# Two PSUM banks for every item of a transformer front, and a new order of four engine queues

## The edit

Every item has two PSUM banks of its own for the whole front: scores and x, then the transposes in the first of them and the keys and queries in the second. The first two items' values go to banks 0 and 2. The fourth item takes banks 4 and 5, and its `sc` waits for the copies of the small key and value products (`kv`) in bank 4 in place of the first item's normalisation; it stands ahead of `pt` 1 in the queue. Waits that guarded the shared banks go, and queries wait for their item's key copies. The first bias product `sb` moves ahead of the first scores. All queues are laid out anew; the front has 2 fillers in its list where it had 9, and the rest has 6 where it had 8, with 5 of the 6 at its end. The arithmetic is the same.

```diff
--- before.py
+++ after.py
@@ -120,35 +120,35 @@
 PT_AT = XW + P
 NORM_W = [D, D, D, D, D >> 1, D >> 2, D >> 2, D >> 3]
 
-ORDER_PE = [("sw", 0), ("fill", 2), ("sc", 0), ("sb", 0), ("sc", 1), ("mix", 0), ("kv", 0), ("sc", 2), ("pt", 0),
-            ("x1", 0), ("fill", 4), ("fill", 1), ("fill", 1), ("pt", 1), ("fill", 1), ("x1", 1), ("nt", 0),
-            ("sc", 3), ("pt", 2), ("kp", 0), ("nt", 1), ("qp", 0), ("x1", 2), ("kp", 1), ("pt", 3), ("vp", 0),
-            ("x1", 3), ("qp", 1), ("nt", 2), ("vp", 1), ("nt", 3), ("kp", 2), ("kp", 3)]
-ORDER_DVE = [("sw", 0), ("st0", 0), ("sb", 0), ("mix", 0), ("as", 0), ("st0", 1), ("pn", 0), ("st0", 2), ("as", 1),
-             ("st1", 0), ("pn", 1), ("no", 0), ("as", 2), ("st1", 1), ("pn", 2), ("no", 1), ("st0", 3), ("as", 3),
-             ("pn", 3), ("st1", 2), ("no", 2), ("vo", 0), ("st1", 3), ("no", 3), ("vo", 1)]
-ORDER_ACT = [("sw", 0), ("ex", 0), ("pt", 0), ("ex", 1), ("pt", 1), ("kv", 0), ("no", 0), ("ex", 2), ("nt", 0),
-             ("no", 1), ("pt", 2), ("nt", 1), ("kh", 0), ("ex", 3), ("kh", 1), ("pt", 3), ("qh", 0), ("no", 2),
-             ("qh", 1), ("nt", 2), ("no", 3), ("nt", 3), ("kh", 2), ("kh", 3)]
-
-
-ORDER_POOL = [("r0", 0), ("r0", 1), ("r0", 2), ("r1", 0), ("r1", 1), ("r0", 3), ("r1", 2), ("r1", 3)]
-LOOP_PE = [("sc", 0), ("fill", 1), ("vp", 2), ("vp", 3), ("tu", 0), ("sc", 1), ("tu", 1), ("rr", 0), ("pv", 0),
-           ("tu", 2), ("sc", 2), ("fill", 1), ("tu", 3), ("rr", 1), ("op", 0), ("pv", 1), ("tu", 4), ("sc", 3),
-           ("rr", 2), ("tu", 5), ("zT", 0), ("pv", 2), ("tu", 6), ("e", 0, 0), ("tu", 7), ("rr", 3), ("e", 0, 1),
-           ("op", 1), ("pv", 3), ("tt", 0, 0), ("oz", 1), ("wf", 1), ("tp", 0, 0), ("zT", 1), ("tt", 0, 1),
-           ("e", 1, 0), ("tp", 0, 1), ("fill", 1), ("e", 1, 1), ("tt", 1, 0), ("wo", 0), ("tt", 1, 1), ("tp", 1, 0),
-           ("tp", 1, 1), ("fill", 1), ("uT", 0), ("wo", 1), ("ff", 0), ("uT", 1), ("fill", 2), ("ff", 1),
-           ("fill", 1), ("fill", 1)]
-LOOP_DVE = [("mx", 0), ("mx", 1), ("vo", 2), ("rc", 0), ("tu", 0), ("vo", 3), ("mx", 2), ("tu", 1), ("mx", 3),
-            ("rc", 1), ("at", 0), ("tu", 2), ("mx", 4), ("tu", 3), ("mx", 5), ("op", 0), ("rc", 2), ("at", 1),
-            ("tu", 4), ("mx", 6), ("tu", 5), ("mx", 7), ("tu", 6), ("rc", 3), ("at", 2), ("e", 0, 0), ("tu", 7),
-            ("e", 0, 1), ("at", 3), ("op", 1), ("e", 1, 0), ("n1", 0), ("e", 1, 1), ("wo", 0), ("wf", 0), ("n1", 1),
+ORDER_PE = [("sw", 0), ("sb", 0), ("sc", 0), ("mix", 0), ("sc", 1), ("sc", 2), ("kv", 0), ("pt", 0), ("x1", 0),
+            ("fill", 1), ("fill", 1), ("sc", 3), ("pt", 1), ("nt", 0), ("x1", 1), ("pt", 2), ("vp", 0), ("kp", 0),
+            ("x1", 2), ("nt", 1), ("qp", 0), ("pt", 3), ("kp", 1), ("nt", 2), ("x1", 3), ("qp", 1), ("vp", 1),
+            ("nt", 3), ("kp", 2), ("kp", 3)]
+ORDER_DVE = [("sw", 0), ("sb", 0), ("st0", 0), ("mix", 0), ("as", 0), ("st0", 1), ("pn", 0), ("st0", 2), ("as", 1),
+             ("st1", 0), ("pn", 1), ("as", 2), ("no", 0), ("st0", 3), ("pn", 2), ("as", 3), ("st1", 1), ("pn", 3),
+             ("no", 1), ("st1", 2), ("no", 2), ("st1", 3), ("no", 3), ("vo", 0), ("vo", 1)]
+ORDER_ACT = [("sw", 0), ("ex", 0), ("kv", 0), ("pt", 0), ("ex", 1), ("pt", 1), ("no", 0), ("ex", 2), ("nt", 0),
+             ("ex", 3), ("pt", 2), ("no", 1), ("kh", 0), ("nt", 1), ("pt", 3), ("no", 2), ("kh", 1), ("qh", 0),
+             ("nt", 2), ("qh", 1), ("no", 3), ("nt", 3), ("kh", 2), ("kh", 3)]
+
+
+ORDER_POOL = [("r0", 0), ("r0", 1), ("r0", 2), ("r1", 0), ("r0", 3), ("r1", 1), ("r1", 2), ("r1", 3)]
+LOOP_PE = [("sc", 0), ("vp", 2), ("vp", 3), ("tu", 0), ("sc", 1), ("tu", 1), ("rr", 0), ("pv", 0), ("tu", 2),
+           ("sc", 2), ("tu", 3), ("rr", 1), ("pv", 1), ("op", 0), ("tu", 4), ("sc", 3), ("tu", 5), ("rr", 2),
+           ("zT", 0), ("pv", 2), ("e", 0, 0), ("tu", 6), ("rr", 3), ("e", 0, 1), ("tu", 7), ("tt", 0, 0), ("op", 1),
+           ("pv", 3), ("tt", 0, 1), ("oz", 1), ("tp", 0, 0), ("tp", 0, 1), ("zT", 1), ("e", 1, 0), ("e", 1, 1),
+           ("wo", 0), ("tt", 1, 0), ("wf", 1), ("tt", 1, 1), ("tp", 1, 0), ("tp", 1, 1), ("wo", 1), ("uT", 0),
+           ("fill", 1), ("uT", 1), ("ff", 0), ("ff", 1), ("fill", 1), ("fill", 1), ("fill", 1), ("fill", 1),
+           ("fill", 1)]
+LOOP_DVE = [("mx", 0), ("mx", 1), ("vo", 2), ("tu", 0), ("rc", 0), ("vo", 3), ("mx", 2), ("tu", 1), ("mx", 3),
+            ("rc", 1), ("at", 0), ("tu", 2), ("mx", 4), ("tu", 3), ("mx", 5), ("at", 1), ("rc", 2), ("tu", 4),
+            ("op", 0), ("mx", 6), ("tu", 5), ("mx", 7), ("at", 2), ("rc", 3), ("e", 0, 0), ("tu", 6), ("e", 0, 1),
+            ("tu", 7), ("at", 3), ("op", 1), ("n1", 0), ("e", 1, 0), ("e", 1, 1), ("n1", 1), ("wo", 0), ("wf", 0),
             ("wo", 1), ("ff", 0), ("ff", 1)]
 LOOP_ACT = [("ex", 0), ("ex", 1), ("tu", 0), ("tu", 1), ("rr", 0), ("ex", 2), ("ex", 3), ("tu", 2), ("tu", 3),
-            ("rr", 1), ("ex", 4), ("ex", 5), ("tu", 4), ("tu", 5), ("rr", 2), ("zT", 0), ("ex", 6), ("ex", 7),
-            ("tu", 6), ("rr", 3), ("tu", 7), ("e", 0, 0), ("tt", 0, 0), ("e", 0, 1), ("zT", 1), ("tt", 0, 1),
-            ("e", 1, 0), ("wo", 0), ("e", 1, 1), ("tt", 1, 0), ("tt", 1, 1), ("wo", 1), ("uT", 0), ("uT", 1)]
+            ("rr", 1), ("ex", 4), ("ex", 5), ("tu", 4), ("tu", 5), ("rr", 2), ("ex", 6), ("zT", 0), ("ex", 7),
+            ("tu", 6), ("e", 0, 0), ("tu", 7), ("tt", 0, 0), ("rr", 3), ("e", 0, 1), ("tt", 0, 1), ("zT", 1),
+            ("wo", 0), ("e", 1, 0), ("e", 1, 1), ("tt", 1, 0), ("tt", 1, 1), ("wo", 1), ("uT", 0), ("uT", 1)]
 
 
 def two_layers(nc, t, out):
@@ -303,16 +303,14 @@
         SW_BANK = 6
         SB_BANK = 5
         KV_BANK = 4
-        KEY_BANK = [5, 5, 5, 2]
-        NORM_BANK = 4
-        VALUE_BANK = [3, 6, 7, 6]
+        VALUE_BANK = [0, 2, 6, 7]
         MIX_BANK = 5
         CENTRE_BANK = 5
-        Q_BANK = 2
+        TURN_BANK = 5
         FILL_BANK = 6
         PV_BANK = 6
         TILE_BANK = [7, 4]
-        X_BANKS = [0, 2, 6, 0]
+        X_BANKS = [0, 2, 6, 4]
 
         def s_banks(t):
             return slice(2 * (t % 2), 2 * (t % 2) + 2)
@@ -500,6 +498,8 @@
                     dve.tensor_scalar(ve[:, i], mv[:, IT * i:IT * i + IT, 1], EPS, None, ALU.add).then_inc(ve_done, 1)
                 elif name == "as":
                     dve.wait_ge(rs_done, i + 1)
+                    if i == 0:
+                        dve.wait_ge(sb_sb, 1)
                     for j in range(IT):
                         dve.scalar_tensor_tensor(out=sc[:, i, j, :], in0=PS[:, x_bank(i, j), P:P + NK],
                                                  scalar=rstd[:, i, j:j + 1], in1=score_b[:, :], op0=ALU.mult,
@@ -685,23 +685,23 @@
                         act.wait_ge(ld_cols, 16)
                     for lo, hi in wide(i * IW, (i + 1) * IW):
                         a = wide_at(lo)
-                        act.activation(nT1[:, a:a + hi - lo], PS[:, NORM_BANK, IW:IW + hi - lo], ACT.Identity,
+                        act.activation(nT1[:, a:a + hi - lo], PS[:, x_bank(i, 0), IW:IW + hi - lo], ACT.Identity,
                                        scale=norm_w[:, 1:2], bias=norm_b[:, 1:2])
                     for w, lo, hi in runs(i * IW, (i + 1) * IW):
-                        last = act.activation(nT0[0:w, lo:hi], PS[0:w, NORM_BANK, lo - i * IW:hi - i * IW], ACT.Identity,
+                        last = act.activation(nT0[0:w, lo:hi], PS[0:w, x_bank(i, 0), lo - i * IW:hi - i * IW], ACT.Identity,
                                               scale=norm_w[0:w, 0:1], bias=norm_b[0:w, 0:1])
                     last.then_inc(nT_sb, 1)
                 elif name == "kh":
                     act.wait_ge(k_ps, i + 1)
                     for j in range(C):
-                        act.activation(kT[:, j, item(i)], PS[:, KEY_BANK[i], j * IW:(j + 1) * IW], ACT.Identity,
+                        act.activation(kT[:, j, item(i)], PS[:, x_bank(i, 1), j * IW:(j + 1) * IW], ACT.Identity,
                                        bias=k_b[:, i * TURNS // ITEMS, j:j + 1]).then_inc(k_sb, 1)
                 elif name == "qh":
                     act.wait_ge(q_ps, i + 1)
                     act.wait_ge(qb_ready, 1)
                     for j in range(C):
                         at = slice(Q_AT[j], Q_AT[j] + Q_COLS[j])
-                        act.activation(qT[:, i, at], PS[:, Q_BANK, at], ACT.Identity, bias=q_bs[:, i, j:j + 1],
+                        act.activation(qT[:, i, at], PS[:, x_bank(i, 1), at], ACT.Identity, bias=q_bs[:, i, j:j + 1],
                                        scale=SCALE0).then_inc(q_sb, 1)
                 elif name == "kv":
                     act.wait_ge(val_ps, 1)
@@ -817,8 +817,8 @@
                         pe.wait_ge(sw_sb, 1)
                     elif i == 3:
 
-                        pe.wait_ge(n_first, 1)
-                        pe.wait_ge(n_second, 1)
+                        pe.wait_ge(val_sb_ready, 1)
+                        pe.wait_ge(key_sb, 1)
```

(38 more changed lines are left out.)

## The program it belongs to

```python
x = x + softmax(layernorm(x) @ W.T + b against ctx) @ ctx      # first attention, 77 keys
x = x + L0_ffn(layernorm(x))      # q, k, v of 1024 rows with widths D, D/2, D/4, D/8 by quarter;
                                  # 8 heads of 32, softmax over 1024 keys, output projection
x = x + attention(ctx, ctx, layernorm(x), mask, 16 heads of 16) @ Wo.T + bo
x = x + x @ weight.T + (x in 4 groups of 64, summed) @ disha
```

## Where the time went without the edit

| | |
|---|---|
| median of 3 runs | 89.82 us |
| the profiled execution | 89.88 us, span 88.2 us, all cores 86.7 to 88.2 us |
| TensorE matmul busy | 79.1 us, 90% of the span |
| VectorE, ScalarE, GpSimd busy | 57%, 44%, 32% |
| chain that ended last | PE 71%, DVE 16%, ACT 7%, issue 3% |
| fillers (L775) | 30 matmuls, 10.4 us |
| granted TensorE clock | full in all 40 slices |

### One profiled run, no edit

How to read it: one execution, slowest core, us unless ns; L and a number is a source line. 1 busy time by engine, 2 the same in 40 slices (tenths; PEclk the granted TensorE clock), 3 DMA queues, 4 the chain that set the end, 5 groups by cost and what they waited for, 6 DMA issues and landing times.

```text
span 88.2 us, 1648 instructions; the slowest of 8 cores (86.7 to 88.2 us)
## 1 busy us (share of the span) xinstructions
PE 79.1 (90%) x599; PEld 55.0 (62%) x599; DVE 49.8 (57%) x134; ACT 39.2 (44%) x98; POOL 27.8 (32%) x63
## 2 busy tenths in 40 slices
PE   4999979869999999789788999979999999998990
PEld 1387957527888696326547475567665976694830
DVE  1110549977845464009696699967952548573450
ACT  2501003439664926813938488394606133741110
POOL 6991033350430429889960002300000410020020
PEclk9999999999999999999999999999999999999999
DMA  1979979700000000000000000000000000000011
GB/s 24 275 176 306 284 225 305 245 6 8 12 9 9 5 8 0 4 0 0 0 0 7 0 0 7 0 0 0 0 7 0 0 0 0 0 0 0 7 60 60
DMA packets 3767, 4.52 MB, mean 51 GB/s; under 512 B 1746, under 2 KB 2607, under 8 KB 3759
## 3 DMA queue, kind: packets, MB, share of 16 engines
q1 hardware_dynamic: 3471, 4.33, 17.4%
q10 hardware_dynamic: 288, 0.09, 0.6%
HBM read 4.07 MB, written 0.26 MB: 49 GB/s over the span
## 4 chain that ended last, share of the span: by engine, by line
PE 71%; DVE 16%; ACT 7%; issue 3%; ACTq 0%
DVE neg_max L551 7%; PE PS L824 7%; PE PS L775 7%; PE PS L783 6%; PE PS L934 5%; PE PS L838 5%; ACT probs L720 4%; PE PS L1051 4%; PE PS L1038 3%; PE PS L947 3%; PE PS L1070 3%; PE PS L1029 2%; PE PS L973 2%; PE PS L1083 2%; DVE probsT L567 2%
## 5 line engine op out<-in xcount | busy, mean ns | idle before, releaser
L367 POOL TENSOR_TENSOR rstd<-ve,half_neg 128x2 f32<-128x2 f32 (+1 forms) x12 | 7.9, 662 | 44.7 <-DVE ve L630 35.4
L551 DVE TENSOR_REDUCE neg_max<-PS 128x1 f32<-128x1024 f32 (+1 forms) x8 | 9.6, 1216 | 4.8 <-PE PS L934 4.8
L775 PE MATMUL PS<-warm 128*128 128x512 bf16 x30 | 10.4, 455 | 1.2 <-DVE warm L478 1.2
L720 ACT ACTIVATE probs<-PS,neg_max 128x1024 f32<-128x1024 f32 (+1 forms) x8 | 8.9, 1112 | 3.8 <-DVE neg_max L551 3.6
L483 DVE BATCH_NORM_STATS2 stats<-PS 128x6 f32<-128x256 f32 x16 | 6.1, 421 | 5.7 <-PE PS L824 4.9
L947 PE MATMUL PS<-score_rhs,probs 128*128 128x128 f32 (+1 forms) x64 | 8.2, 271 | 0.5 <-ACT probs L720 0.5
L947 PEld LDWEIGHTS PS<-score_rhs,probs 128*128 128x128 f32 (+1 forms) x64 | 6.7, 140 | 2.6 <-ACT probs L720 1.3
L775 PEld LDWEIGHTS PS<-warm 128*128 128x128 bf16 x30 | 3.4, 115 | 5.6 <-issue 2.8
L783 PE MATMUL PS<-nT,w_qkv 128*128 128x256 f32 (+1 forms) x24 | 6.8, 380 | 0.0
L729 ACT ACTIVATE probsT<-PS 128x512 f32<-128x512 f32 (+1 forms) x8 | 4.5, 563 | 4.5 <-PE PS L947 4.5
L934 PE MATMUL PS<-kT,qT 32*64 32x512 f32 (+1 forms) x44 | 5.3, 621 | 1.2 <-ACT kT L697 0.9
(11 more groups left out here) (133 smaller groups left out, 148.0 us busy)
## 6 DMA issues: line engine op xcount, KB each, us to landing
xT<-in_xT SPq DMA_DIRECT2D x4, 256.0 KB, 5.2
w_qkv<-in_w_qkv SPq DMA_DIRECT2D x1, 896.0 KB, 10.1
w_o<-in_w_o SPq DMA_DIRECT2D x1, 512.0 KB, 10.2
w_out<-in_w_out SPq DMA_DIRECT2D x1, 512.0 KB, 10.5
w<-in_w SPq DMA_DIRECT2D x1, 256.0 KB, 3.2
rows<-in_rows SPq DMA_DIRECT2D x1, 256.0 KB, 10.2
out<-res SPq DMA_DIRECT2D x2, 128.0 KB, 1.8
v_b<-in_v_b SPq DMA_DIRECT2D x1, 128.0 KB, 10.1
```

Of the source, the lines that this page charges most:

```text
L367: return pool.tensor_tensor(dst, src, half_neg[:, 0:n], ALU.pow)
L551: dve.tensor_reduce(neg_max[0:m, t:t + 1], PS[0:m, s_banks(t), :].rearrange("p b k -> p (b k)"), X_AXIS, ALU.max, negate=True).then_inc(s_ ...
L720: act.activation(probs[0:m, t % 4, :], PS[0:m, s_banks(t), :].rearrange("p b k -> p (b k)"), ACT.Exp, bias=neg_max[0:m, t:t + 1], accum_ou ...
L775: pe.matmul(PS[:, bank, :], warm[:, 0:P], warm[:, :], start=True, stop=True)
```

## Timing with the edit

New time over old: 1.0072, so slower.

The changed kernel takes 90.6 us (median of 12 runs, 89.93 to 91.44) beside 89.92 us for the kernel before. The ratio, which leaves out disturbed runs (those over 1.5% above the fastest of their kernel, 2 of the 12 here), is 1.0072, with a 95% interval of 1.0043 to 1.0102: slower by 0.7%, where 1.2 us less had been forecast. The profiled execution took 90.54 us, with a span of 88.8 us on the slowest core. Lines from 476 on have moved by a few numbers, and from 840 on by up to 18.

What follows compares the result with a forecast made beforehand. TensorE's queue was taken to bound the kernel where the change acts. Gains of 0.8 us (front) and 0.5 us (end) sum to 1.3, less 0.1 for missed waits: 89.8 - 1.2 = 88.6 us, range 87.5 to 89.9.

Steps and rivals of the forecast that it cites:

- Its view of the front: Front: the fourth item's scores, 1.40 us of TensorE's full stretch, move into its hole, where only 1.46 us of fillers run.
- waits that it might have missed: Whole kernel: 0.1 us taken off the summed gain of 1.3 us for waits that stepping through the queues misses.
- The middle hardly changes: VectorE's maxima and copies keep their order.: Middle, after the front and before the end: VectorE's order of maxima and copies stays, so no gain or loss was counted.
- the fillers that leave the front free of cost, but for two: Front: leaving fillers cost nothing before, except two in the chain, 0.43 us together, whose place the first bias product takes.
- Stepping the queues through in order, I get the last key copy done 0.8 us earlier.: Front, up to the last key copy: a gain of 0.8 us, as not all of the 1.40 us is kept.
- waits of TensorE behind the later second item: Front: second item's moments start near 22.2 instead of 20.81 us, its normalisation and transposes some 0.5 us later.
- At the end ... I give this 0.5 us.: End: the 1.06 us weight-centring product moves into TensorE's wait for exponentials, energies' reductions run back to back; gain 0.5 us.
- The strongest rival named ahead: Front: VectorE and ScalarE stall on the fourth item's scores, second item's rows 2 us later; about 90.5 us; slower side 0.11.

## Afterwards

### Why the prediction was wrong

The prediction said 88.6 us, faster by 1.2 us; the kernel became slower by 0.7%. Its view of the front was right in kind. Its statement on the middle of the kernel was wrong, and it left out the clock. These two cost 1.49 and about 1.0 us, where the forecast kept back 0.1 us for waits that it might have missed.

- **The main cause.** The change moves one entry, the first output tile's sum, moments and centring, behind the second pair's value product in TensorE's list and behind the fifth tile's copy in VectorE's. VectorE takes 1.55 us for it. In its old place it fills the time in which VectorE has to wait for the exponentials. In the new one VectorE idles 1.31 us, and the seventh tile's maximum then waits behind it. That maximum comes 19.28 us after the first pair scores in place of 17.80, TensorE waits 1.41 us in place of 0.66 ahead of the next value product, and the kernel's last result is 1.49 us later than without the move. With that entry alone put back on both engines, everything else changed, the kernel took 88.08 us against 90.6, ratio to the kernel before 0.9816 (0.9771 to 0.9861); 1.49 us of this difference is the last result that comes earlier at full clock (47.13 in place of 48.62 us after the pair scores), and the other 1.0 goes with a low clock that became rare. Put back on VectorE alone it gave 89.16 us, as VectorE then waited 0.75 us for TensorE's late product.

- **"The middle hardly changes: VectorE's maxima and copies keep their order."** This is the step that failed. The maxima and copies do keep their order among themselves, but the entry of 1.55 us between them had moved across three others, the fifth tile's copy among them, and now stands right ahead of the seventh tile's maximum. An engine's queue in order is delayed by whatever stands ahead, not only by its own kind. The Trainium skill, TensorE: Matmul & The Clock Gate, section "Architectural detail: the array is 16× 32×32, not 1× 128×128", says that VectorE and ScalarE take their queues strictly first in, first out. The trace of the changed kernel agrees: TensorE's last score product of the pair ended near 54.2 us, and the maximum of it started at 55.36, right behind the centring.

- **The clock, which the prediction did not mention.** It called the fillers that leave the front free of cost, but for two, looked only at the time that they took, and said nothing of those that leave the end. Before, a filler and the transposes for the first tile's last product stood in TensorE's wait for the last normalisation, and 0.37 us of it were empty. In the changed order nothing stands there: TensorE idles 0.81 us, and on six of the eight cores of the profile the granted clock then fell to 0.5, that is from 2.4 to 1.2 GHz, for some 3 us. The next product took 2.07 us in place of 1.13, and the last result came 1.2 to 1.4 us later on such a core. Over all 12 runs of eight cores, 43 of 96 core records show the mean clock of 0.98 that goes with it. As the metric is the slowest of eight cores, such a core set the time in 9 of the 10 runs that the ratio uses. With three fillers of 0.81 us together in that wait, 0 of 80 records had the low clock, and the kernel took 89.63 us: the clock cost about 1.0 us. The Trainium skill, TensorE: Matmul & The Clock Gate, section "What's actually happening", describes two states of 1.2 and 2.4 GHz and an activity monitor that runs freely, not in step with the kernel. That the same instructions met the low clock on some cores and not on others agrees with it (43 of 96).

- **"Stepping the queues through in order, I get the last key copy done 0.8 us earlier."** The direction was right and the size too small: from the first item's scores to the first pair scores the kernel takes 28.60 us in place of 29.89, a gain of 1.29. The forecast kept back about 0.6 us for waits of TensorE behind the later second item. A wait did come: TensorE stands idle 0.92 us ahead of the first item's transposes, and over the stretch it idles 2.81 us against 2.70 before, so the gain is in its busy time, 25.78 us against 27.19. It is not the fourth item's scores alone: the first bias product, 0.40 us, has left the stretch for the place of two fillers (0.43 us) ahead of it. How much each part gives was not run apart. With the front changed alone, the kernel took 88.69 us (ratio 0.9864).

- **"At the end ... I give this 0.5 us."** From the third maximum of the energies to the last result the changed order takes 48.62 - 35.80 = 12.82 us, against 47.57 - 33.91 = 13.66: 0.84 us, more than forecast. The product that centres the last weight fell only partly into a wait: it runs from 75.55 to 76.42, and the exponentials that TensorE's next transposes need end at 75.90. Against this, the third maximum comes 34.30 - 33.91 = 0.39 us later even with the moved entry in its old place. There TensorE's energies stand right behind the transposes of the second tile's normalised rows and wait for ScalarE's copy of them, 70.61 to 71.00 in the changed kernel. In the kernel before, this row stood between them and covered the copy (70.20 to 70.58):

```profile
70.16 0.54 PE PS L1038 x5
```

That this is the whole of the 0.39 us was not run apart. The end and the later maximum together are worth 0.44 us (47.57 to 47.13), so the forecast 0.5 came near by luck, as a larger gain less a loss that it did not name.

- **The account.** Front -1.29, late entry +1.49, rest of the new order -0.44: -0.24 us at full clock, and 89.63 - 89.89 = -0.26 us was measured with the clock held up. The low clock adds about 1.0, and 90.6 - 89.92 = +0.7 us is what was measured. The strongest rival named ahead, a stall of the front's queues behind the fourth item with 90.5 us, had the side right and the place wrong; that its time is near the 90.6 us measured is luck.

### What to carry to other kernels

When a list of an in-order engine is laid out anew, compare it entry by entry with the old one and price each entry that crosses another by its own duration and by what it waits for; an entry of 1.5 us belongs in the gap where its engine waits anyway, and its producer on the other engine must move with it. A filler is judged by the clock of what follows it, not by whether it lies on the chain, and on eight cores a clock that falls on some of them is paid in nearly every run. When a change of many parts moves the time little, run its halves alone: here they measured -1.2 and +2.4 us, and the whole +0.7.

### What the runs showed of the hardware that was not expected

- A wait of 0.81 us of TensorE, behind products that the trace shows as busy, was followed by half the clock on 43 of 96 core records, and with 0.16 us left of it on none of 80. The far longer wait of 1.41 us in the middle was followed by full clock on all eight cores of the profile. So in this kernel the length of a wait alone does not tell whether the clock falls.
- The same wait of 0.81 us brought the low clock on 43 of 96 core records with the late entry and on 2 of 32 with it early, though the instructions around the wait are the same. With the changed loops behind the old front it was 8 of 32. Why the share differs was not settled, and the last two kernels have only 4 runs each.
- The same program on eight cores repeats its stretches within 0.03 us on nearly all cores, while the start of the first scores varies by 1.4 us (6.59 to 7.96 before). Differences of 0.2 us can be read in stretches and not in spans.
